# Gates and experts in one block: the eight largest sought in the logits, the second layer as sixteen small products

## What was changed

`gates` and `experts` become one block. The tail chunk is turned first (`ORDER`). The eight largest are sought in the logits, whose peak is then the largest candidate; the exponential of the candidates is taken by itself, that of `gate` beside it, and the division moves behind the pooling and into the mask `own`. The picks go half by half. The second layer is one product for each expert, with the channels on the partitions, and VectorE turns it.

```diff
-        TURNS = (12, 14, 16, 18)
+        ORDER = (NCH - 1, *range(NCH - 1))
+        HALF_IN = HT // 4 + 1
+        TURNS = (16, 18, 20, 22)
         @block.vector
-            dve.tensor_reduce(peak[:], peaks[:], AX.X, ALU.max).then_inc(v, 1)
-            dve.wait_ge(r_mm, 1)
-            dve.tensor_reduce(low[:], ps_peaks.rearrange("o (q r) -> o r q", q=QUARTERS), AX.X, ALU.max, negate=True).then_inc(v, 1)
...
-            dve.tensor_copy(npeak[:], ps_low).then_inc(v, 1)
-            dve.wait_ge(r_mm, 3)
-            dve.tensor_reduce(total[:], ps_norm, AX.X, ALU.add).then_inc(v, 1)
...
-            dve.tensor_scalar(gate[:], gate[:], over[:], None, ALU.mult).then_inc(v, 1)
-            for h in range(HALVES):
-                dve.max(best[:, h], gate[:, h]).then_inc(best_in, 1)
+            dve.wait_ge(l_ev, HALF_IN)
+            dve.max(best[:, 0], gate[:, 0]).then_inc(best_in, 1)
+            dve.wait_ge(l_ev, NCH)
+            dve.max(best[:, 1], gate[:, 1]).then_inc(best_in, 1)
             dve.wait_ge(best_in, 2)
             for q in range(0, QUARTERS, 2):
                 dve.tensor_copy(cand[:, :, q, :], best[quarter(q)]).then_inc(cand_in, 1)
             dve.wait_ge(cand_in, QUARTERS)
+            dve.max(top[:], flat(cand)).then_inc(top_in, 1)
+            dve.wait_ge(top_in, 1)
+            for q in range(0, QUARTERS, 2):
+                dve.tensor_scalar(npeak[quarter(q)], top[:, 0:1], -1.0, None, ALU.mult).then_inc(npeak_in, 1)
+            dve.wait_ge(e_cand_in, 1)
+            dve.max(e_top[:], flat(e_cand)).then_inc(e_top_in, 1)
+            dve.wait_ge(e_top_in, 1)
+            dve.match_replace(flat(rest), e_top[:], flat(e_cand), 0.0).then_inc(rest_done, 1)
             dve.wait_ge(rest_done, 1)
+            dve.tensor_tensor(chosen[:], e_cand[:], rest[:], ALU.subtract).then_inc(chosen_done, 1)
             dve.wait_ge(chosen_done, 1)
-            for q in range(0, QUARTERS, 2):
+            for q in range(QUARTERS):
                 dve.tensor_copy(taken[quarter(q)], chosen[:, :, q, :]).then_inc(taken_in, 1)
...
+            left(0)             # match_replace of half 0, behind its exponential
+            picks(0)            # gate - other
+            left(1)
+            tokens_first(0, 1)  # transpose of half 0
...
+            picks(1)
...
+            tokens_first(1, 3)
+            dve.wait_ge(r_mm, 1)
+            dve.tensor_reduce(total[:], ps_norm, AX.X, ALU.add).then_inc(over_in, 1)
+            dve.wait_ge(over_in, 1)
+            dve.reciprocal(over[:], total[:]).then_inc(over_in, 1)
+            dve.wait_ge(over_in, 2)
+            dve.tensor_scalar(own_over[:], own, over[:], None, ALU.mult).then_inc(over_in, 1)
             dve.wait_ge(pool_mm, 1)
             for b in range(IMAGES):
-                dve.tensor_copy(fourths[:, b], ps_pool[:, None, b * C:(b + 1) * C].broadcast_to([128, LANES, C])).then_inc(pool_ev, 1)
+                dve.tensor_scalar(fourths[:, b], ps_pool[:, None, b * C:(b + 1) * C].broadcast_to([128, LANES, C]), over[:], None, ALU.mult).then_inc(pool_ev, 1)
...
             dve.wait_ge(o_mm, 1)
-            dve.tensor_tensor(o_each[:], ps_o[:], own_expert[:, :, None].broadcast_to([128, E, C]), ALU.mult).then_inc(o_ev, 1)
-            dve.wait_ge(o_ev, 1)
-            dve.tensor_reduce(o_row[:], o_each[:].rearrange("p e c -> p c e"), AX.X, ALU.add).then_inc(o_ev, 1)
+            for q in range(QUARTERS):
+                dve.transpose(o_row[quarter(q)], ps_o[0:C, 0:EG]).then_inc(o_ev, 1)
...
         @block.scalar
+            act.wait_ge(top_in, 1)
+            for q in range(1, QUARTERS, 2):
+                act.activation(npeak[quarter(q)], top[:, 0:1], ACT.Copy, scale=-1.0).then_inc(npeak_in, 1)
+            act.wait_ge(npeak_in, QUARTERS)
+            act.activation(e_cand[:]..., cand[:]..., ACT.Exp, bias=npeak[0:EG]).then_inc(e_cand_in, 1)
+            act.activation(gate[LASTQ, :, QCOLS:], ..., ACT.Exp, bias=npeak[LASTQ], accum_out=norm[LASTQ, 2:3]).then_inc(e_done, 1)
+            for h in range(HALVES):
+                act.activation(gate[:, h, 0:QCOLS], gate[:, h, 0:QCOLS], ACT.Exp, bias=npeak[:], accum_out=norm[:, h:h + 1]).then_inc(e_done, 1)
+            act.preload_act_table_set(GELU_SET)
...
-            act.activation(hidden[:], ps_h[:]....broadcast_to([H, QUARTERS, EG]), ACT.Gelu).then_inc(h_done, 1)
+            act.activation(hidden[:], ps_h, ACT.Gelu).then_inc(h_done, 1)
         @block.tensor
+            pe.wait_ge(u_ev, NCH)
             tokens_turned(range(0, TURNS[0]))
-            pe.matmul(ps_o[:]..., ones[:], w2_b[:]..., start=True, stop=False)
-            pe.wait_ge(best_in, 2)
-            idle_products(pe, pool_bank[:], ident16, 3)
-            pe.wait_ge(chosen_done, 1)
-            idle_products(pe, pool_bank[:], ident16, 2)
-            for k in (1, 2, 3):
-                pe.wait_ge(picked, k)
-                idle_products(pe, pool_bank[:], ident16, 2)
-            pe.wait_ge(turned, 2)
+            pe.wait_ge(l_ev, NCH)
+            pe.matmul(ps_h..., w1_b[:], lanes, start=True, stop=False)
+            pe.matmul(ps_o[0:C, 0:EG], w2_b[:], lanes, start=True, stop=False)
+            pe.wait_ge(e_done, 3)
+            pe.matmul(ps_norm, same_row, norm[:], start=True, stop=True).then_inc(r_mm, 1)
+            for k in (1, 2):
+                pe.wait_ge(left_out, k)
+                idle_products(pe, pool_bank[:], ident16, 3)
+            pe.wait_ge(turned, 1)
...
             pe.wait_ge(h_done, 1)
-            pe.matmul(ps_o[:]..., hidden[:]..., w2[:]..., start=False, stop=True).then_inc(o_mm, 1)
+            for e in range(E):
+                end = pe.matmul(ps_o[0:C, 0:EG].rearrange("c (b e) -> c b e", b=IMAGES)[:, :, e], w2[:, e], hidden[:, :, e], start=False, stop=e == E - 1)
+            end.then_inc(o_mm, 1)
```

More of the change, by code:

```diff
@@ L217, in _ @@
             for name in late:
-                sp.dma_start(res[name][:], d[name]).then_inc(ld_late, 16)
+                rows = d[name].rearrange("o e c -> (o e) c") if name == "w2_b" else d[name]
+                sp.dma_start(res[name][:], rows).then_inc(ld_late, 16)
             sp.wait_ge(ld_late, 16 * len(late))
@@ L1439, with gates_experts @@
 LASTQ = slice((QUARTERS - 1) * EG, QUARTERS * EG)
-def gates(nc, d, res):
+def gates_experts(nc, d, res):
     with ExitStack() as ctx:
@@ L1447, in gates @@
         sem = lambda name: ctx.enter_context(nc.semaphore(name))
-        u2, gate, gate_w, ident, peaks = res["u2"], res["gate"], res["gate_w"], res["ident"], res["peaks"]
+        t2, u2, gate_w, ident, ident16 = res["t2"], res["u2"], res["gate_w"], res["ident"], res["ident16"]
         gate_b = res["late"][:, 2 * C + E:]
-        u_cm = [sb(f"c_u_cm{i}", [IMAGES * C, 512]) for i in range(2)]
-        banks = [ctx.enter_context(nc.psum_tensor(f"c_bank{i}", [128, 512], F32)) for i in range(4)]
@@ L1453, in gates @@
[L1453 to L1515, removed]
-            for h in range(HALVES):
[L1518 to L1537, removed]
+        w1, w1_b, w2, w2_b = res["w1"], res["w1_b"], res["w2"], res["w2_b"]
@@ L1538, in experts @@
         const = unpacked(res["pack"])
-        same_row, own, own_expert = const["same_row"], const["own"], const["own_expert"]
+        same_row, own = const["same_row"], const["own"]
         own_lane, lanes = const["own_lane"], const["lanes"][0:E]
         W = IMAGES * C
+        gate = sb("c_gate", [128, HALVES, QCOLS + HTAIL])
+        u_cm = [sb(f"c_u_cm{i}", [W, 512]) for i in range(2)]
         other = sb("d_other", [128, HALVES, QCOLS + HTAIL])
@@ L1546, in experts @@
         tail_t = sb("d_tail_t", [128, HALVES, EG])
-        peak, npeak, total, over = (sb(f"d_col{i}", [128, 1]) for i in range(4))
-        low, low_rep = sb("d_low", [1, EG]), sb("d_low_rep", [1, QUARTERS, EG])
-        norm = sb("d_norm", [128, 2])
+        npeak, total, over = (sb(f"d_col{i}", [128, 1]) for i in range(3))
+        own_over = sb("d_own_over", [128, IMAGES])
+        norm = sb("d_norm", [128, 4])
         best = sb("d_best", [128, HALVES, TOP])
-        cand, rest, chosen = (sb(f"d_cand{i}", [EG, HALVES, QUARTERS, TOP]) for i in range(3))
-        top = sb("d_top", [EG, TOP])
+        cand, e_cand, rest, chosen = (sb(f"d_cand{i}", [EG, HALVES, QUARTERS, TOP]) for i in range(4))
+        top, e_top = sb("d_top", [EG, TOP]), sb("d_e_top", [EG, TOP])
         taken = sb("d_taken", [128, HALVES, TOP])
-        ones = sb("d_ones", [1, 128])
         fourths = sb("d_fourths", [128, IMAGES, LANES, C])
         pooled = sb("d_pooled", [128, IMAGES, E])
-        hidden = sb("d_hidden", [H, QUARTERS, EG])
-        o_each = sb("d_o_each", [128, E, C])
+        hidden = sb("d_hidden", [H, IMAGES, E])
         o_row = sb("d_o_row", [128, C])
@@ L1564, in experts @@
         banks = [ctx.enter_context(nc.psum_tensor(f"d_bank{i}", [128, 512], F32)) for i in range(4)]
-        pool_bank = ctx.enter_context(nc.psum_tensor("d_ps_pool", [128, 512], F32))
```

(191 more changed lines are left out.)

## What the kernel has to compute

```python
logits = einsum('bsd,ed->bse', x, gate_w) + gate_b
probs = softmax(logits, axis=1)                       # over the tokens
topv, topi = top_k(probs of each image and expert, 8)
pooled = einsum('bked,bke->bed', x[topi], topv)       # eight tokens, weighted
h = gelu(concat(pooled, 1) @ weight1[e])              # for each expert
out = concat(h, 1) @ weight2[e]
outputs[topi] += out * topv                           # back to the tokens
t = t + outputs
```

## Baseline

| what | before |
|---|---|
| time, median of three | 480.66 us |
| profiled execution: time / span of its slowest core | 480.54 / 478.7 us |
| spans of the cores | 473.2 to 478.7 us |
| busy: PE, DVE, ACT, POOL | 87%, 73%, 70%, 12% |
| PE busy and granted clock, 442 to 450 us | 5.70 us, 0.96 |
| 450 to 454 us | 1.42 us, 0.50 |
| 454 to 458 us | 4.00 us, 0.50 |
| 458 to 464 us | 6.00 us, 0.59 |
| 464 to 469.5 us | 5.50 us, 1.00 |
| 469.5 to 475 us | 3.72 us, 0.84 |

### Profiler output for the unedited kernel

One profiled execution on the slowest core, in us unless ns is written; L12 is line 12 of the kernel. 1 busy time (PEld: TensorE's weight loads), 2 busy tenths in 40 slices (PEclk: granted clock), 3 DMA queues, 4 the chain that ended last, 5 costly groups with the idle time before them and its releaser, 6 DMA issues. The chain is left out here.

```text
span 478.7 us, 8562 instructions; the slowest of 8 cores (473.2 to 478.7 us)
## 1 busy us (share of the span) xinstructions
PE 415.5 (87%) x3474; PEld 178.3 (37%) x3474; DVE 348.0 (73%) x421; ACT 333.1 (70%) x561; POOL 58.5 (12%) x61
## 2 busy tenths in 40 slices
PE   0599999979758898889999999998999999787695
PEld 0378777843412222222323332332233333222353
DVE  2575768845912541455699999999999999998562
ACT  2329769663658998999999888886989897212511
POOL 0575443210361000000000000000000000000000
PEclk9999999958969999999999999999999999999767
DMA  6000000000020000000000000000000000000001
GB/s 171 0 0 3 2 1 1 1 1 0 1 52 1 1 1 0 4 0 3 2 2 1 3 1 1 1 1 1 2 1 1 1 1 1 1 0 0 2 2 70
DMA packets 1890, 4.11 MB, mean 9 GB/s; under 512 B 553, under 2 KB 985, under 8 KB 1850
## 3 DMA queue, kind: packets, MB, share of 16 engines
q1 hardware_dynamic: 1306, 2.89, 2.1%
q10 hardware_dynamic: 544, 0.66, 0.5%
HBM read 2.06 MB, written 0.84 MB: 6 GB/s over the span
## 5 line engine op out<-in xcount | busy, mean ns | idle before, releaser
L1266 DVE SCALAR_TENSOR_TENSOR b_wid<-b_prob 128x3136 f16<-128x3136 f32 (+1 forms) x50 | 168.2, 3417 | 3.6 <-ACT b_prob L1183 3.6
L1183 ACT ACTIVATE b_prob<-b_psum 128x784 f32<-128x784 f32 (+1 forms) x200 | 152.6, 827 | 22.9 <-PE b_psum L1004 11.7
L1083 PE MATMUL b_psum<-b_prob,b_u_sc 128*32 128x384 f32 (+3 forms) x800 | 86.2, 506 | 1.8 <-ACT b_y_out L1214 1.1
L1004 PE MATMUL b_psum<-right,left 99*128 99x392 f16 (+1 forms) x400 | 85.2, 332 | 1.5 <-ACT b_prob L1183 1.3
L1173 ACT ACTIVATE b_wid<-b_psum 128x1088 f32<-128x1088 f32 (+12 forms) x72 | 73.1, 1026 | 7.9 <-PE b_psum L1013 7.3
L1013 PE MATMUL b_psum<-right,left 96*128 96x512 f16 (+8 forms) x188 | 48.1, 363 | 15.8 <-ACT b_wid L1173 9.7
L1004 PEld LDWEIGHTS b_psum<-right,left 99*128 99x128 f16 (+1 forms) x400 | 30.4, 98 | 81.0 <-ACT b_prob L1183 65.5
L927 DVE TENSOR_TENSOR b_e_sum<-b_wid,b_e_sum 128x1344 f32<-128x1344 f32 (+12 forms) x16 | 17.6, 1120 | 27.5 <-ACT b_wid L1173 27.4
L1528 POOL MEMSET gate<- 96x64 f32 x1 | 0.1, 148 | 296.3 <-POOLq L839 296.3
L927 DVE TENSOR_TENSOR b_prob<-b_wid,b_prob 128x1344 f32<-128x1344 f32 (+12 forms) x16 | 17.6, 1119 | 25.7 <-ACT b_wid L1173 25.6
L1013 PEld LDWEIGHTS b_psum<-right,left 96*128 96x128 f16 (+1 forms) x188 | 13.2, 99 | 59.8 <-ACT b_wid L1173 41.8
(11 more groups left out here) (279 smaller groups left out, 468.2 us busy)
## 6 DMA issues: line engine op xcount, KB each, us to landing
a_x_cm<-x SPq DMA_DIRECT2D x1, 784.0 KB, 7.5
right<-left SPq DMA_DIRECT2D x3, 196.0 KB, 3.3
w_sb<-w SPq DMA_DIRECT2D x2, 256.0 KB
out<-d_o_all SPq DMA_DIRECT2D x1, 512.0 KB, 2.7
pack<-c_pack ACTq DMA_DIRECT2D x1, 374.0 KB, 9.3
out<-d_o_all SPq DMA_DIRECT2D x1, 288.0 KB, 3.0
b_col_dram<-b_row_sb SPq DMA_DIRECT2D x14, 1.5 KB
pack<-c_pack ACTq DMA_DIRECT2D x1, 131.0 KB, 7.3
```

Of the source, the lines that this page charges most:

```text
L1004: end = pe.matmul(out[:, a, :], left[i][0:rows, t * 128:t * 128 + m], right[i][0:rows, n0 + a * h:n0 + (a + 1) * h], start=True, stop=True)
L1083: end = pe.matmul(y_banks[q * C:(q + 1) * C, k, 0:w], u_sc[0:m, i, t, :], group_columns(prob[n % P_BUFS][0:m], q, k), start=t == 0, stop=F ...
L1183: act.activation(prob[n % P_BUFS][0:m, c * GR:(c + 1) * GR].rearrange("p (a n) -> p a n", a=2), bank_of(JOB["p", n, c])[0:m, :, 0:CH], ACT ...
L1266: dve.scalar_tensor_tensor(wid[n % W_BUFS][0:m, 0:N], p, PSCALE * C1 / C2, p, ALU.add, ALU.mult, accum_out=w_sum[0:m, n:n + 1]).then_inc(w ...
```

## Measured

Change in run time: -0.85%.

The changed kernel takes 476.80 us, the median of four runs (476.52 to 477.30), against 480.42 us before, the median of four. One of those four, 508.34 us, was a slow one; the ratio of the fast runs is 0.9915, with a 95% interval of 0.9897 to 0.9934. By the medians the kernel became 3.6 us faster (3.4 against the median of the other three), where 7.6 us were forecast; 476.8 lies above the range of 471.2 to 475.2.

A forecast was written before the change was run, and what follows sets the result against it. In the last 37 us small operations hand over to each other and no engine is full. Sum: 7.0 - 1.3 + 1.3 - 0.3 + 0.9 = 7.6 us, 480.7 to 473.1 us, range 471.2 to 475.2.

The forecast's parts named there:

- The search for the eight largest: Behind token attention, searching in the logits: the later half's search ends at about 449.3 instead of 456.33, 7.0 us earlier.
- The added small operations: On the path to the picks: negated peak per quarter, small exponential of the candidates, two more VectorE copies; 1.3 us added.
- TensorE's lag behind VectorE: Pooling began 1.65 us behind VectorE, held by turns, bias product and idle products; 1.3 us of that would go.
- The scaling that now stands in the eviction of the pooled sums: Behind the pooling, scaling placed ahead of the eviction: 0.3 us added.
- The second layer, as sixteen small products: Products take 0.7 to 1.2 us, like the one replaced; four small transposes replace mask and sum: 0.9 us won.
- strongest way to slower: Clock low to the end, about 7 us, and sixteen products costing 3 us more: 483 us; chance of slower 0.02.

## Review

### Why the prediction was wrong

The main cause of the gap: the prediction kept the clock of the kernel before, 1.00 under the pooling and the expert layers, though the change took away work of TensorE that had brought it there. Before, the granted clock had fallen from 1.00 to 0.50 (2.4 to 1.2 GHz) as well. But then TensorE had turns, a bias product over 512 columns and eleven idle products (products without a use), and was busy for 4.00 of 4 us from 454 to 458 and again from 458 to 462 on core 7; on seven of eight cores the clock was back within 1.1 us of the start of the pooling. The change moved turns right behind the logits, made the bias product narrow and left six idle products, and the pooling starts sooner. On four of eight cores the clock was now low under most or all of the chain of products that sets the end: 13.7 us from pooling to the second store on one of the two slowest cores, 9.7 on a core that had its clock back. With fifteen idle products more in TensorE's waits, and nothing else changed, the clock stayed at 1.00 until the second expert layer or later on all eight cores and the kernel took 473.53 us instead of 476.80; the forecast was 473.1. That idle products brought the clock up before is shown too: without them that kernel took 483.46 us instead of 480.75. What the earlier turns and the narrower bias product did to the clock was not tried alone.

Point by point:

- The search for the eight largest, now in the logits, was to end 7.0 us earlier. Counted from the start of the stage it ended at 7.6 us instead of 14.1, so 6.5 us earlier. The tail chunk of the tokens now goes first, and the last full chunk's logits land 0.5 us later for it. Nearly right.
- The added small operations were put at 1.3 us. From the end of the search to the last turned picks the kernel before took 6.1 us and the changed one 7.7: 1.6 us.
- TensorE's lag behind VectorE was to shrink by 1.3 us. Before, the pooling began 1.65 us behind the last turned picks (2.1 behind the first half of them, for which it waits) and ended 2.7 us behind the last. Now its first half runs ahead of the last picks and its second half starts 0.05 us behind; it ended 0.8 us behind them at full clock and 1.3 at half. So 1.4 to 1.9 us were won. The lag did go, but the work that made it was also what brought the clock up, and the sum took the one without the other.
- The scaling that now stands in the eviction of the pooled sums was put at 0.3 us. At full clock the eviction ended 0.65 us behind the pooling instead of 0.53, so it costs 0.1.
- The second layer, as sixteen small products, was to win 0.9 us. The products took 1.12 us at full clock, inside the 0.7 to 1.2 that were named, where the one product before took 1.07; VectorE's work behind them took 0.98 us instead of 1.80. That is 0.8 us won. At half clock the sixteen took 1.80 us; with the old form put back into the changed kernel the stage was 0.9 us longer on the cores whose clock was low throughout, and the time 477.96 us, though the intervals of the two overlap.
- With these sizes the sum at full clock is 6.5 - 1.6 + 1.9 - 0.1 + 0.8 = 7.5 us, next to the 7.6 of the forecast; that the misses of the single terms cancel is luck. The cores that had the clock for most of the chain took 26.2 us for the stage instead of the 33.2 of most cores before: 7.0 us.
- The step that failed is the one on the clock: the sum had no term for it. The prediction named a clock that stays low to the end as its strongest way to slower, but as all or nothing, with about 7 us, for which it showed no rows, and odds of 0.02. What came was 4.0 us on the two worst cores and 2.4 us on two others, out of eight, and a result that was still faster. The time is that of the slowest core: one with 4.0 us lost and one with 2.4, whose stage began 1.5 us later, ended together at 474.7 us.

The Trainium skill says on its page "TensorE: Matmul & The Clock Gate", in Part 1 (The HAM clock gate), that "the default state is throttled, and activity releases the throttle". The runs agree in part. Without its six idle products the changed kernel had a clock of 0.50 under the chain of products on all eight cores and took 477.90 us; without its eleven the kernel before took 483.46 instead of 480.75. But not every activity released it: on the slowest core of the changed kernel it stayed at 0.50 through 8 us in which TensorE was busy throughout.

What stays open: why, in the changed kernel, the clock came back on four cores within 4 us and on two not at all, and why on two more it fell only 17.5 us into the stage, under the chain, and not 12.4 to 13.2 us into it, in TensorE's wait. The stage began at 438.9 to 439.8 us on the cores where the clock came back and at 440.6 to 442.7 on the others. But with the old second layer put back, a core whose stage began at 439.5 kept the low clock to the end, so the start alone doesn't tell it, and no run moved the start alone.

### What to carry to other kernels

When a change shortens a chain on VectorE, ask what TensorE did meanwhile: work that looks like filler, or like a delay, may hold the clock for the products behind it, and its loss is paid there: eleven idle products cost the kernel before 2.1 us ahead of the pooling, and without them it was 2.7 us slower. Read the granted clock in windows over the stretch that sets the end, on every core and not on one; the time is that of the slowest of eight, and here the clock alone parted them by up to 4.0 us. Then fill TensorE's waits up to where the chain begins, and price the chain at both clocks (0.58 and 1.04 us for the same four turns here).

### What was not expected of the hardware

The busy share of TensorE didn't tell the clock. On the slowest core of the changed kernel PE was busy for 4.00 of 4 us from 458 to 462 and again from 462 to 466, with the products of the expert layers and the turns in between, and the clock stayed at 0.50. With more idle products in the waits ahead, it stood at 1.00 until 461 to 465 us. And the same program on eight cores of a chip, apart by at most 4 us at the start of the stage (each counted from its own first instruction), took 26.2, 28.6 or 30.2 us for it.
